# Six banks for u*B, the skip product moved, and two units shared out anew in a state space layer

## The chip, the cores and the metric

One Trainium2 chip, 8 of its cores, each with 4 of the 32 images and all the weights. The metric is the device time in microseconds of the slowest core; of several runs the median stands. Profiles are of one execution, on the slowest core (core 5 here).

## What is computed

The reference embeds 16 patches of each image (192 values a token), runs four Mamba layers, and then a mixture of eight experts with two chosen per token. Around the change only the state space part of a layer matters (384 inner channels, 16 states):

```python
dt = softplus(einsum('btr,dr->btd', dt, dtw) + dtb)
A  = -exp(A_log)
dA = exp(einsum('btd,dn->btdn', dt, A))
dBu = (dt * xc)[..., None] * Bs[:, :, None, :]
h = dA_t * h + dBu_t                 # over the tokens t of a sequence
y = einsum('bdn,bn->bd', h, C_t)     # sum over the 16 states
y = ys + xc * Dp                     # the skip term
```

## The kernel before

A core has 64 tokens (4 sequences of 16). Inner channels lie on 128 partitions in three chunks (`C = 3`). The 16 states are cut into 8 units of two states (`NU`), each unit a block of 128 x 384 values. Per layer and unit i there are these steps, and each engine takes its own in an order written out by hand at the top of the file (L54 to L60):

- **D i** on ScalarE (`decay`, L706): the decay exp(dt*A). For units in `DTA_ACT` (0, 4, 7) ScalarE writes it directly, in six instructions of 128 x 60 (L713), one for each state and chunk, with A as the scale. For the others GpSimd first multiplies dt by A (**A i**, `times_A`, L1124), and one instruction of 128 x 360 takes the exponential (L719).
- **B i** on VectorE (`times_B`, L882) for units 0 and 1: u*B into a PSUM bank. For units 2 to 7 TensorE makes u*B, two units at a time (**P j**, `outer_pair`, L459), from transposed u (`u_transposes` L442, copied by ScalarE in **V**, L724) and a diagonal matrix of B.
- **S i** on VectorE (`scan`, L894; the last unit in two halves, L899): the recurrence, from the decay in SBUF and u*B in PSUM, in the order of `SCAN_ORDER`.
- **C i** (`times_C`): the product with C, on GpSimd (L1133, units 0 to 4) or VectorE (L915 and L911, units 5 to 7). GpSimd needs C in SBUF; ScalarE copies it there from PSUM in three groups (**K g**, `C_copy`, L729).
- **Y i** on TensorE (`y_sum`, L494): a unit's products are added up in psY by four matmuls against the identity. The sum starts with the skip term xc*D (`y_skip`, L482). VectorE then gates the sum (`gate_y`, L923).

The u*B results lie in a ring of five PSUM banks (`ring`, L237), taken in turn: psX2, psZ, the second bank of psB, psO, and the first bank of psC, which also holds C for states 0 to 7 until K has copied it. The sixth scan reuses the first scan's bank. On TensorE the order within a layer is: the sums of softplus (L429, L432), the broadcast rows of B (`B_rows`, L465, which wait for GpSimd's split parts BCs), u's transposes, the broadcast rows of C, the skip product, one filler matmul on zeros (`add_zeros`, L549), the pairs, the sums over the units. `B_rows` write the first bank of psB.

Each engine takes its own instructions in order; semaphores count finished steps. Where an instruction has several waits, the others stand ahead of it as instructions of their own.

Of the kernel before, what the change touches and what calls it, by code (L numbers as in the profile page):

```python
# [17 lines left out]
D = 192  # L18
# [5 lines left out]
B = 32  # L24
BC = B // CORES
NTOK = BC * T
C = DI // 128
# [15 lines left out]
CT = C * NTOK  # L43
# [4 lines left out]
NU = (2,) * 8  # L48
UNITS = len(NU)
U0 = tuple(sum(NU[:i]) for i in range(UNITS))  # L50
DTA_ACT = (0, 4, 7)
PE_PAIRS = ((2, 3), (4, 5), (6, 7))
CB_GROUPS = ((0, 1), (2, 3), (4,))
ACT_ORDER = (("D", 0), ("V", 0), ("D", 1), ("D", 3), ("K", 0), ("K", 1), ("D", 2), ("D", 5), ("K", 2), ("D", 4),  # L54
             ("D", 6), ("D", 7))
DVE_ORDER = (("B", 0), ("B", 1), ("S", 0), ("S", 1), ("S", 3), ("S", 2), ("S", 5), ("C", 5), ("S", 4), ("S", 6),
             ("C", 6), ("S", 7), ("C", 7))
POOL_ORDER = (("A", 1), ("A", 3), ("A", 2), ("A", 5), ("C", 0), ("C", 1), ("A", 6), ("C", 3), ("C", 2), ("C", 4))
PE_ORDER = (("P", 0), ("P", 1), ("P", 2), ("Y", 0), ("Y", 1), ("Y", 5), ("Y", 3), ("Y", 2), ("Y", 6), ("Y", 4),
            ("Y", 7))  # L60


def units_of(order, step):
    return [i for s, i in order if s == step]


DTA_POOL = units_of(POOL_ORDER, "A")
B_ORDER, SCAN_ORDER = units_of(DVE_ORDER, "B"), units_of(DVE_ORDER, "S")
P_ORDER, Y_ORDER = units_of(PE_ORDER, "P"), units_of(PE_ORDER, "Y")
NB_DVE = sum(NU[i] for i in B_ORDER)  # L70
NB_PE = (NST - NB_DVE) // 2
HC_DVE, HC_POOL = units_of(DVE_ORDER, "C"), units_of(POOL_ORDER, "C")
DECAY_ORDER, CB_ORDER = units_of(ACT_ORDER, "D"), units_of(ACT_ORDER, "K")
NPOOL = sum(NU[i] for i in HC_POOL)


# [2 lines left out]
CONV_ORDER = ((0, 0), (1, 0), (2, 0), (1, 1), (3, 0), (2, 1), (1, 2), (3, 1), (2, 2), (3, 2))  # L79

SPLIT = SCAN_ORDER[-1]
SCANS = UNITS + NU[SPLIT] - 1
YC_DVE = len(HC_DVE) + NU[SPLIT] - 1
CONV_DVE = units_of(CONV_ORDER, 0)
# [3 lines left out]
BUSY = dict(tok=12, tok_T=1, in_first=2, x_proj=0, abs=2, softplus=0, uT=1, norm=3, in_proj=0, hT=13, logits=2)  # L88
# [5 lines left out]
def tower_program(nc, patches, tok_w, tok_b, in_w, xp_w, dt_w, out_w, lngb, gtok, smalls, a_log,  # L94
# [9 lines left out]
    with ctx:  # L104
# [68 lines left out]
        uT = sb("uT", [128, C, 128])  # L173
# [47 lines left out]
        psC = pb("psC", [128, 2, 512])  # L221

        psX2, psZ = pb("psX2", [128, 512]), pb("psZ", [128, 512])

        psB = pb("psB", [128, 2, 512])

        psY, psO = pb("psY", [128, 512]), pb("psO", [128, 512])
# [6 lines left out]
        y_in = psY[:, 0:CT].rearrange("p (c n) -> p c n", c=C)  # L234
        bT_out = psO[0:NTOK, 0:2 * NB_PE]
        uT_out = psO[:, 0:C * 128].rearrange("p (c n) -> p c n", c=C)
        ring = (psX2, psZ, psB[:, 1, :], psO, psC[:, 0, :])  # L237
        RING = len(ring)
        B_all, C_all = psB.rearrange("p b n -> p (b n)"), psC.rearrange("p b n -> p (b n)")
        NB = 512 // NTOK  # L240

# [11 lines left out]
            return buf[:, U0[i] * CT:(U0[i] + NU[i]) * CT]  # L253

        def dBu(i):
            return ring[SCAN_ORDER.index(i) % RING][:, 0:NU[i] * CT]

        def by_state(ap, i):
            return ap.rearrange("p (n c t) -> p c n t" if i == SPLIT else "p (c n t) -> p c n t", c=C, n=NU[i])
# [22 lines left out]
        B_mm, C_mm, Cb_done = sem("B_mm"), sem("C_mm"), sem("Cb_done")  # L282
# [3 lines left out]
        uB_done, scan_done = sem("uB_done"), sem("scan_done")  # L286
# [25 lines left out]
        with nc.Block() as block:  # L312
# [49 lines left out]
            def _(pe):  # L362
# [63 lines left out]
                def softplus_sum(l):  # L426

                    pe.wait_ge(xabs_done, l + 1)
                    pe.matmul(dt_in, ident[:, :], xabs[:, :, :], start=False, stop=False, skip_group_check=True)  # L429
                    keep_busy(BUSY["softplus"])  # L430
                    pe.wait_ge(lnw_done, l + 1)
                    pe.matmul(dt_in, ident[:, :], lnw[:, :, :], start=False, stop=True,  # L432
                              skip_group_check=True).then_inc(sum_mm, 1)
# [12 lines left out]
                def outer_pair(l, j):  # L446

                    pe.wait_ge(uT_done, l + 1)
                    pe.wait_ge(Bd_done, l + 1)
                    q = max(SCAN_ORDER.index(i) for i in PE_PAIRS[j])  # L450
                    if q >= RING - 1:

                        pe.wait_ge(Cb_done, len(CB_GROUPS) * l + 2)
                    if q >= RING:
                        pe.wait_ge(scan_done, SCANS * l + q - RING + 1)
                    for c in range(C):
                        for h, i in enumerate(PE_PAIRS[j]):
                            rows = slice(h * NTOK, (h + 1) * NTOK)
                            mm = pe.matmul(by_state(dBu(i), i)[:, c, :, :], uT[rows, c, :], Bd[rows, 2 * j:2 * j + 2, :],  # L459
                                           start=True, stop=True, skip_group_check=True)  # L460
                    mm.then_inc(dBu_mm, 1)
# [8 lines left out]
                def B_rows(l):  # L470
                    pe.wait_ge(bc_lo, l + 1)
                    if l == 0:
                        pe.wait_ge(sel_done, 1)
                    broadcasts(B_all, 0, NB_DVE, B_mm)
# [4 lines left out]
                def y_skip(l):  # L479

                    pe.wait_ge(xd_done, l + 1)
                    pe.matmul(psY[:, 0:CT], ident[:, :], xd[:, :, :].rearrange("p c n -> p (c n)"),  # L482
                              start=True, stop=False, skip_group_check=True)
# [62 lines left out]
                def add_zeros(n):  # L546

                    for i in range(n):
                        pe.matmul(psY[:, CT:512], zeros[:, :], zeros[:, 0:1].to_broadcast([128, 512 - CT]), start=False,  # L549
                                  stop=False, skip_group_check=True)  # L550
# [5 lines left out]
                for l in range(LAYERS):  # L556
                    pe.wait_ge(ld_in[l], 16)
                    in_proj_conv(l)
                    in_proj_gate(l)
                    if l == 0:  # L560
                        pe.wait_ge(ld_xp, 32)
                    else:
                        pe.wait_ge(ld_lay[l], LDLAY)
                    keep_busy(BUSY["x_proj"])
                    x_proj(l)
                    if l < LAYERS - 1:
                        gain_rows(l)
                    if l == LAYERS - 1:
                        keep_busy(BUSY["abs"])
                    softplus_sum(l)  # L570
                    B_rows(l)
                    u_transposes(l)
                    C_rows(l)
                    y_skip(l)
                    add_zeros(BUSY["uT"])
                    for step, i in PE_ORDER:
                        dict(P=outer_pair, Y=y_sum)[step](l, i)
                    out_proj(l)
                    if l == LAYERS - 1:
                        residual_transposes()  # L580
                    if l < LAYERS - 1:
                        residual_in(l)
                        keep_busy(BUSY["norm"])
                        norm_out(l)
                        keep_busy(BUSY["in_proj"])
# [88 lines left out]
            def _(act):  # L674
# [31 lines left out]
                def decay(l, i):  # L706

                    if i in DTA_ACT:
                        act.wait_ge(dt_done, l + 1)
# [16 lines left out]
                def C_copy(l, g):  # L726
                    i, n = CB_GROUPS[g][0], sum(NU[j] for j in CB_GROUPS[g])
                    act.wait_ge(C_mm, NST // NB * l + banks_to(CB_GROUPS[g][-1]))
                    act.activation(Cb[:, U0[i]:U0[i] + n, :].rearrange("p n t -> p (n t)"),  # L729
# [47 lines left out]
                for l in range(LAYERS):  # L777
# [6 lines left out]
                    if l < LAYERS - 1:  # L784
                        gain_copy(l)
                    for step, i in ACT_ORDER:
                        dict(D=decay, K=C_copy, V=u_copy)[step](l, i)
# [43 lines left out]
            def _(dve):  # L831
# [42 lines left out]

                def times_B(l, i):
                    n0, n = U0[i], NU[i]
                    q = SCAN_ORDER.index(i)
                    dve.wait_ge(B_mm, l + 1)
                    dve.wait_ge(z_done, l + 1)
                    if q >= RING:  # L880
                        dve.wait_ge(scan_done, SCANS * l + q - RING + 1)
                    dve.tensor_tensor(by_state(dBu(i), i), u[:, :, :].unsqueeze(2).to_broadcast([128, C, n, NTOK]),  # L882
                                      B_all[:, state_cols(n0, n)].rearrange("p (n t) -> p n t", n=n).unsqueeze(1)
                                      .to_broadcast([128, C, n, NTOK]), ALU.mult).then_inc(uB_done, 1)
# [17 lines left out]
                def times_C(l, i):  # L902
                    n0, n = U0[i], NU[i]
                    dve.wait_ge(C_mm, NST // NB * l + banks_to(i))

                    dve.wait_ge(Cb_done, len(CB_GROUPS) * (l + 1))
                    if i == SPLIT:
# [186 lines left out]
            def _(pool):  # L1094
# [33 lines left out]
                def times_C(l, i):  # L1128
                    n = NU[i]
                    pool.wait_ge(scan_done, SCANS * l + SCAN_ORDER.index(i) + 1)  # L1130
                    g = [i in group for group in CB_GROUPS].index(True)
                    pool.wait_ge(Cb_done, len(CB_GROUPS) * l + CB_ORDER.index(g) + 1)
                    pool.tensor_tensor(by_state(unit(hs, i), i), by_state(unit(hs, i), i),  # L1133
# [106 lines left out]
```

## Time and profile before

| | |
|---|---|
| three runs | 131.04, 131.10, 131.28 us; median 131.1 |
| profiled execution | 131.74 us; span of its slowest core 130.0 us |
| spans of the eight cores | 128.2 to 130.0 us |
| granted TensorE clock, mean of a core | 0.996 to 1.000 of full speed |
| busy share of the span | PE 89%, VectorE 64%, ScalarE 52%, GpSimd 42% |
| the chain that ended last, by engine | PE 54%, VectorE 18%, issue 11%, ScalarE 8%, DMA 5% |

Busy shares are means over stages of different kinds. A layer takes some 22.5 us, and of that about 11.8 us from the sum dt (L873) to the gating of y; the change lies in this part. Start times are in us from the start of the span, then follows the duration. Several like instructions in a row stand in one line with their count, and their duration is that from the first start to the last end. In brackets stands the idle time of the engine ahead of a line and what ended it. The ends of matmuls are modelled. "issue" is time in which an engine waited for nothing that the profile shows.

### The profile page before, as it was taken

The numbers are of one execution on the slowest core, as the hardware profiler recorded it, in microseconds if no ns is written. First come the engines' busy times: TensorE is split into PE (matmuls) and PEld (weight loads), VectorE is DVE, ScalarE is ACT, GpSimd is POOL, SyncE is SP. The second block draws the span as 40 slices with busy tenths as digits, with TensorE's granted clock in tenths as the row PEclk, the third lists the DMA queues.
The fourth block names the chain that finished last, engine by engine and source line by source line (L and its number), as shares of the span: only waits on it lengthen the run. The fifth ranks groups of instructions, "written<-read, shape, count | busy, mean of one in ns | idle before, by whom it ended". The sixth has DMA issues, their size and how long they took to land.

```text
span 130.0 us, 2645 instructions; the slowest of 8 cores (128.2 to 130.0 us)
## 1 busy us (share of the span) xinstructions
PE 116.0 (89%) x918; PEld 83.4 (64%) x918; DVE 82.9 (64%) x219; ACT 67.0 (52%) x194; POOL 54.4 (42%) x85
## 2 busy tenths in 40 slices
PE   7989989988898999889899988979998999999970
PEld 2248857975785788588579848747984434647840
DVE  6606479985546999354799936479973569825121
ACT  3004789800776981277698137769802265508101
POOL 4001489934128994413899342489930000000000
PEclk9999999999999999999999999999999999999999
DMA  2975999100029399999999999995000000000000
GB/s 57 249 165 111 234 243 223 51 3 0 3 39 270 60 228 212 241 275 275 253 271 268 249 242 255 239 227 167 4 0 0 5 0 0 0 5 0 0 0 15
DMA packets 8068, 16.70 MB, mean 129 GB/s; under 512 B 1948, under 2 KB 4440, under 8 KB 8056
## 3 DMA queue, kind: packets, MB, share of 16 engines
q1 hardware_dynamic: 7256, 16.22, 51.5%
q10 hardware_dynamic: 800, 0.32, 1.4%
q8 instruction: 7, 0.11, 0.4%
q14 instruction: 5, 0.04, 0.1%
HBM read 16.49 MB, written 0.05 MB: 127 GB/s over the span
## 4 chain that ended last, share of the span: by engine, by line
PE 54%; DVE 18%; issue 11%; ACT 8%; DMA 5%; DVEq 0%; SPq 0%; ACTq 0%
DVE hs L894 12%; PE psY L494 7%; PE psY L636 6%; DMA tokw_sb<-in_tok_w_dram 5%; ACT dA L713 5%; PE psZ L380 4%; PE psO L506 4%; PE psC L380 3%; PE psY L544 3%; PE psX L416 3%; PE psC L616 2%; PE psB L616 2%; DVE hs L915 2%; PE psX L432 2%; PE psB L403 2%
## 5 line engine op out<-in xcount | busy, mean ns | idle before, releaser
L494 PE MATMUL psY<-hs,ident 128*128 128x192 f32 x128 | 23.5, 336 | 1.0 <-DVE hs L915 1.0
L494 PEld LDWEIGHTS psY<-hs,ident 128*128 128x128 f32 x128 | 20.4, 189 | 3.5 <-DVE hs L915 2.2
L713 ACT ACTIVATE dA<-dt,na_sb 128x60 f32<-128x60 f32 x72 | 18.2, 334 | 3.3 <-DVE dt L873 3.3
L1133 POOL TENSOR_TENSOR hs<-hs,Cb 128x384 f32<-128x384 f32 x20 | 19.4, 994 | 0.0
L1124 POOL TENSOR_TENSOR dtA<-dt,na_sb 128x384 f32<-128x384 f32 x20 | 16.6, 851 | 0.7 <-POOL BCs L1107 0.7
L544 PE MATMUL psY<-zeros 128*128 128x512 bf16 x41 | 12.9, 454 | 1.0 <-DVE zeros L955 1.0
L719 ACT ACTIVATE dA<-dtA 128x360 f32<-128x360 f32 x20 | 9.1, 496 | 2.3 <-POOL dtA L1124 2.3
L743 ACT ACTIVATE squares<-psO 64x192 f32<-64x192 f32 x3 | 1.0, 324 | 14.9 <-PE psO L506 14.9
L636 PE MATMUL psY<-wo_sb,hs 128*64 128x192 f32 x96 | 8.5, 329 | 0.0
L544 PEld LDWEIGHTS psY<-zeros 128*128 128x128 bf16 x41 | 4.3, 114 | 5.8 <-issue 3.0
L894 DVE TENSOR_TENSOR_SCAN hs<-dA,psX 128x384 f32<-128x384 f32 x8 | 7.6, 950 | 0.5
L459 PE MATMUL psB<-Bd,uT 64*128 64x128 f32 x48 | 7.5, 289 | 0.0
L636 PEld LDWEIGHTS psY<-wo_sb,hs 128*64 128x64 f32 x96 | 6.6, 137 | 1.3 <-issue 0.5
L894 DVE TENSOR_TENSOR_SCAN hs<-dA,psZ 128x384 f32<-128x384 f32 x8 | 7.4, 927 | 0.0
L804 ACT ACTIVATE dA<-hb 128x384 f32<-128x384 f32 x8 | 4.1, 520 | 6.4 <-DVE hb L1023 6.2
L1158 POOL TENSOR_TENSOR xd<-xc,sm_sb 128x192 f32<-128x192 f32 x4 | 2.0, 510 | 10.7 <-ACT xc L686 10.7
L506 PE MATMUL psO<-outw_sb,yg 128*64 128x192 f32 x24 | 4.6, 330 | 1.6 <-DVE yg L923 1.6
L380 PE MATMUL psZ<-xT,inw_sb 96*128 96x128 f32 x48 | 6.0, 275 | 0.0
L459 PEld LDWEIGHTS psB<-Bd,uT 64*128 64x128 f32 x48 | 5.9, 187 | 0.0
L380 PEld LDWEIGHTS psZ<-xT,inw_sb 96*128 96x128 f32 x48 | 5.7, 192 | 0.0
L850 DVE SCALAR_TENSOR_TENSOR acc<-psC,sm_sb,acc 128x60 f32<-128x60 f32 (+2 forms) x24 | 5.5, 270 | 0.3
L915 DVE TENSOR_TENSOR hs<-hs,psC 128x384 f32<-128x384 f32 x8 | 4.4, 555 | 1.5 <-DVE hs L894 0.5
(187 smaller groups left out, 245.5 us busy)
## 6 DMA issues: line engine op xcount, KB each, us to landing
wo_sb<-in_wo_dram SPq DMA_DIRECT2D x8, 576.0 KB, 16.8
wia_sb<-in_wi_dram SPq DMA_DIRECT2D x8, 288.0 KB, 14.2
inw_sb<-in_in_w_dram SPq DMA_DIRECT2D x3, 576.0 KB, 7.9
bi_sb<-in_bi_dram SPq DMA_DIRECT2D x2, 768.0 KB
wib_sb<-in_wi_dram SPq DMA_DIRECT2D x16, 96.0 KB, 14.9
outw_sb<-in_out_w_dram SPq DMA_DIRECT2D x4, 288.0 KB, 5.8
xpw_sb<-in_xp_w_dram SPq DMA_DIRECT2D x4, 192.0 KB
wia_sb<-in_wi_dram SPq DMA_DIRECT2D x8, 96.0 KB, 14.3
```

The source lines that it names most:

```text
L380: return pe.matmul(dst, inw_sb[:, l % 2, k, e * 128:(e + 1) * 128], xT[:, l, k, :], start=(k == 0), stop=(k == 1))
L459: mm = pe.matmul(by_state(dBu(i), i)[:, c, :, :], uT[rows, c, :], Bd[rows, 2 * j:2 * j + 2, :], start=True, stop=True, skip_group_check=True)
L494: mm = pe.matmul(y_in, ident[:, :], by_state(unit(hs, i), i)[:, :, n, :], start=False, stop=last, skip_group_check=True)
L506: mm = pe.matmul(psO[0:NTOK, 0:D], yg[:, c, :], outw_sb[:, l, c, :], start=(c == 0), stop=(c == C - 1))
L544: pe.matmul(bank[:, :], zeros[:, :], zeros[:, 0:1].to_broadcast([128, 512]), start=True, stop=True)
L636: mm = pe.matmul(down[o * NTOK:(o + 1) * NTOK, :], hgT[:, p % 2, f, o * NTOK:(o + 1) * NTOK], wo_sb[:, 2 * p + o, f, :], start=(p == 0 and ...
L713: a = act.activation(seqs(by_state(unit(dA, i), i)[:, c, n, :])[:, :, 1:T], seqs(dt[:, c, :])[:, :, 1:T], ACT.Exp, scale=na_sb[:, l, c, U0 ...
L719: act.activation(seqs(unit(dA, i))[:, :, 1:T], seqs(unit(dtA, i))[:, :, 1:T], ACT.Exp).then_inc(dA_done, 1)
L894: dve.tensor_tensor_scan(unit(hs, i), unit(dA, i), dBu(i), 0.0, ALU.mult, ALU.add).then_inc(scan_done, 1)
L915: dve.tensor_tensor(by_state(unit(hs, i), i), by_state(unit(hs, i), i), C_all[:, state_cols(n0, n)].rearrange("p (n t) -> p n t", n=n).uns ...
L1124: pool.tensor_tensor(by_state(unit(dtA, i), i), dt[:, :, :].unsqueeze(2).to_broadcast([128, C, n, NTOK]), na_sb[:, l, :, n0:n0 + n].unsque ...
L1133: pool.tensor_tensor(by_state(unit(hs, i), i), by_state(unit(hs, i), i), Cb[:, U0[i]:U0[i] + n, :].unsqueeze(1).to_broadcast([128, C, n, N ...
```

## The change

- u*B gets six banks: the first bank of psB, which holds the rows of B until both u*B products of VectorE have read them, comes to the ring. Which scan uses which bank is written out (`SLOTS`, by place in the scan order), and a pair on TensorE waits for exactly what held its two banks before: the products u*B, the copies of C's first bank (`CB_BANK0`, all three groups here), or a scan.
- The skip product moves from behind the rows of C to just behind the softplus sums, and the filler matmul goes.
- ScalarE writes the decays of unit 2 directly too; GpSimd's A 2 goes.
- The product with C of unit 5 moves from VectorE to GpSimd, so the third copy of C takes four states and not two.
- The orders of all four engines are written anew.

```diff
-DTA_ACT = (0, 4, 7)
+DTA_ACT = (0, 2, 4, 7)
-CB_GROUPS = ((0, 1), (2, 3), (4,))
-ACT_ORDER = (("D", 0), ("V", 0), ("D", 1), ("D", 3), ("K", 0), ("K", 1), ("D", 2), ("D", 5), ("K", 2), ("D", 4),
-             ("D", 6), ("D", 7))
-DVE_ORDER = (("B", 0), ("B", 1), ("S", 0), ("S", 1), ("S", 3), ("S", 2), ("S", 5), ("C", 5), ("S", 4), ("S", 6),
-             ("C", 6), ("S", 7), ("C", 7))
-POOL_ORDER = (("A", 1), ("A", 3), ("A", 2), ("A", 5), ("C", 0), ("C", 1), ("A", 6), ("C", 3), ("C", 2), ("C", 4))
-PE_ORDER = (("P", 0), ("P", 1), ("P", 2), ("Y", 0), ("Y", 1), ("Y", 5), ("Y", 3), ("Y", 2), ("Y", 6), ("Y", 4),
+CB_GROUPS = ((0, 1), (2, 3), (4, 5))
+ACT_ORDER = (("D", 0), ("V", 0), ("K", 0), ("D", 1), ("K", 2), ("K", 1), ("D", 3), ("D", 5), ("D", 6), ("D", 2),
+             ("D", 4), ("D", 7))
+DVE_ORDER = (("B", 0), ("B", 1), ("S", 0), ("S", 1), ("S", 3), ("S", 5), ("S", 6), ("S", 2), ("C", 6), ("S", 4),
+             ("S", 7), ("C", 7))
+POOL_ORDER = (("A", 1), ("A", 6), ("A", 3), ("A", 5), ("C", 0), ("C", 1), ("C", 5), ("C", 3), ("C", 2), ("C", 4))
+PE_ORDER = (("P", 0), ("P", 1), ("P", 2), ("Y", 0), ("Y", 1), ("Y", 5), ("Y", 3), ("Y", 6), ("Y", 2), ("Y", 4),
             ("Y", 7))
...
+CB_BANK0 = max(CB_ORDER.index(g) for g, us in enumerate(CB_GROUPS) if U0[us[0]] < 512 // NTOK) + 1
...
+SLOTS = (0, 1, 2, 3, 4, 0, 5, 1)
+SLOT_B, SLOT_C = 4, 5
...
-        ring = (psX2, psZ, psB[:, 1, :], psO, psC[:, 0, :])
-        RING = len(ring)
+        ring = (psX2, psZ, psB[:, 1, :], psO, psB[:, 0, :], psC[:, 0, :])
...
-            return ring[SCAN_ORDER.index(i) % RING][:, 0:NU[i] * CT]
+            return ring[SLOTS[SCAN_ORDER.index(i)]][:, 0:NU[i] * CT]
...
-                    q = max(SCAN_ORDER.index(i) for i in PE_PAIRS[j])
-                    if q >= RING - 1:
-
-                        pe.wait_ge(Cb_done, len(CB_GROUPS) * l + 2)
-                    if q >= RING:
-                        pe.wait_ge(scan_done, SCANS * l + q - RING + 1)
+                    for q in [SCAN_ORDER.index(i) for i in PE_PAIRS[j]]:
+                        if SLOTS[q] == SLOT_B:
+                            pe.wait_ge(uB_done, len(B_ORDER) * (l + 1))
+                        if SLOTS[q] == SLOT_C:
+                            pe.wait_ge(Cb_done, len(CB_GROUPS) * l + CB_BANK0)
+                        if SLOTS[q] in SLOTS[:q]:
+                            pe.wait_ge(scan_done, SCANS * l + SLOTS.index(SLOTS[q]) + 1)
...
                     softplus_sum(l)
+                    y_skip(l)
                     B_rows(l)
                     u_transposes(l)
                     C_rows(l)
-                    y_skip(l)
-                    add_zeros(BUSY["uT"])
...
-                    q = SCAN_ORDER.index(i)
                     dve.wait_ge(B_mm, l + 1)
                     dve.wait_ge(z_done, l + 1)
-                    if q >= RING:
-                        dve.wait_ge(scan_done, SCANS * l + q - RING + 1)
```

## Rows read from the trace of the kernel before

**Rows 1.** The chain of waits, first and third layer: start us, us, what.

```profile
26.63 0.46 issue
...
72.28 0.04 issue
72.33 0.56 DVE hs L915
...
72.94 2.23 PE psY L494 x12
```

**Rows 2.** Timeline of VectorE, third layer: S0, S1, S3, S2, S5, C5, S4, S7.

```profile
65.33 0.95 DVE L894 TENSOR_TENSOR_SCAN hs<-dA,psX 128x384 f32<-128x384 f32 x1
66.20 0.93 DVE L894 TENSOR_TENSOR_SCAN hs<-dA,psZ 128x384 f32<-128x384 f32 x1
67.16 0.95 DVE L894 TENSOR_TENSOR_SCAN hs<-dA,psB 128x384 f32<-128x384 f32 x1
68.03 0.93 DVE L894 TENSOR_TENSOR_SCAN hs<-dA,psO 128x384 f32<-128x384 f32 x1
68.87 0.93 DVE L894 TENSOR_TENSOR_SCAN hs<-dA,psC 128x384 f32<-128x384 f32 x1
69.93 0.55 DVE L915 TENSOR_TENSOR hs<-hs,psC 128x384 f32<-128x384 f32 x1
70.41 0.95 DVE L894 TENSOR_TENSOR_SCAN hs<-dA,psX 128x384 f32<-128x384 f32 x1
...
72.80 0.99 DVE L899 TENSOR_TENSOR_SCAN hs<-dA,psB 128x192 f32<-128x192 f32 x2
```

**Rows 3.** Timeline of ScalarE, third layer: D0, V, D1 with D3, K0 with K1.

```profile
63.77 1.53 ACT L713 ACTIVATE dA<-dt,na_sb 128x60 f32<-128x60 f32 x6 [0.93 <-DVE dt L873]
65.20 0.47 ACT L724 ACTIVATE uT<-psO 128x384 f32<-128x384 f32 x1
65.57 0.88 ACT L719 ACTIVATE dA<-dtA 128x360 f32<-128x360 f32 x2
66.36 0.63 ACT L729 ACTIVATE Cb<-psC 128x256 f32<-128x256 f32 x2
```

**Rows 4.** Groups by line and shape, 60 to 79 us: busy us, mean ns | idle before.

```profile
L1133 POOL TENSOR_TENSOR hs<-hs,Cb 128x384 f32<-128x384 f32 x5 | 4.9, 1000 | 0.0
...
L719 ACT ACTIVATE dA<-dtA 128x360 f32<-128x360 f32 x5 | 2.3, 496 | 0.6 <-POOL dtA L1124 0.6
...
L729 ACT ACTIVATE Cb<-psC 128x256 f32<-128x256 f32 x2 | 0.6, 366 | 0.0
```

**Rows 5.** Timeline of GpSimd, third layer: four A; C0, C1; C3, C2, C4.

```profile
63.87 3.32 POOL L1124 TENSOR_TENSOR dtA<-dt,na_sb 128x384 f32<-128x384 f32 x4 [0.17 <-POOL BCs L1107]
67.15 1.95 POOL L1133 TENSOR_TENSOR hs<-hs,Cb 128x384 f32<-128x384 f32 x2
...
69.85 2.92 POOL L1133 TENSOR_TENSOR hs<-hs,Cb 128x384 f32<-128x384 f32 x3
```

**Rows 6.** Timeline of TensorE, third layer: B rows, y_skip, P0's ends, P1, P2, last Y.

```profile
63.75 0.29 PE L465 MATMUL psB<-BCs,selb 128*128 128x64 bf16 x4 [0.48 <-POOL BCs L1107]
...
65.47 0.57 PE L482 MATMUL psY<-xd,ident 128*128 128x192 f32 x2
...
66.11 0.37 PE L459 MATMUL psB<-Bd,uT 64*128 64x128 f32 x1
...
66.77 0.27 PE L459 MATMUL psB<-Bd,uT 64*128 64x128 f32 x1
...
67.25 0.37 PE L459 MATMUL psC<-Bd,uT 64*128 64x128 f32 x1
...
68.27 0.37 PE L459 MATMUL psB<-Bd,uT 64*128 64x128 f32 x1
...
73.69 1.46 PE L494 MATMUL psY<-hs,ident 128*128 128x192 f32 x8
```

**Rows 7.** The page's granted TensorE clock in 40 slices, in tenths (9: 90% or more).

```profile
PEclk9999999999999999999999999999999999999999
```

## The prediction

> **What bounds the kernel now.** I read four views in turn: the chain of waits, then the timelines of the third layer by engine, then the grouped durations, then TensorE's own timeline. Three layers of four are alike, and the first differs in one place.
>
> In the chain, a layer's state space part ends with C6 on VectorE (72.33, 0.56 long) and then twelve matmuls L494 in 2.23, which end at 75.17 [rows 1]. The reader is to see that the last matmuls wait for one late product and then run without a stop. In the first layer the same C6 is preceded by 0.46 in which VectorE waits for nothing that the profile shows, where the third layer has 0.04 [rows 1]. That is 0.42 us paid once.
>
> Behind C6 stands VectorE: from S0 (65.33) scans and products follow each other almost without a gap. A scan that reads psX2 or psB takes 0.95 and the next starts 0.87 after it; one from psZ, psO or psC takes 0.93, with the next 0.84 after it (68.03 to 68.87) [rows 2]. S5 is followed by C5, its own product, so C5 starts 1.06 after S5 and S4 another 0.48 later [rows 2]. Removing C5 therefore offers 1.06 + 0.48 - 0.84 = 0.70, and putting S2 between S6 and C6 about 0.2 more: 0.9 a layer, if VectorE alone set the end. The other engines decide how much of it arrives.
>
> **The change, part by part** (times on the third layer's clock).
>
> *ScalarE.* D0 starts at 63.77 and ends at 65.30; V0 follows 1.43 after D0's start, the next one 0.37 later [rows 3]. Two decays from dtA take 0.88 with 0.496 each, so a step is 0.39; two copies K take 0.63 with 0.366 each, a step of 0.26 [rows 3, 4]. In the new order: K0 65.57, D1 65.83 to 66.33, K2 66.22, K1 66.48 to 66.85, D3 66.74 to 67.24, D5 67.22 (its input A5 ends at 67.19 [rows 5]) to 67.72, D6 67.61 to 68.11, D2 68.00, D4 69.43 to 70.96, D7 70.86 to 72.39. Writing unit 2 directly costs 1.43 - 0.39 = 1.04 more here and saves GpSimd one A. K2, now four states wide, costs about 0.1 more. VectorE's order covers both, except that K0 ahead of D1 delays S1: D1 ends at 66.33 and not 0.26 earlier.
>
> *VectorE and TensorE.* S0 came 0.03 after D0's end [rows 2, 3], so S1 starts at 66.36 and not 66.20. P0 started at 66.11 [rows 6]; now unit 2 lies in S0's bank, so P0 waits for S0's end (66.28). P2's first matmul came 0.15 after the scan it waited for (S3's end at 68.11, 68.27) [rows 2, 6], so P0 starts at 66.43, takes 0.93 as before (66.11 to 66.77 + 0.27) and ends at 67.36; S3 follows 0.12 later, as it did [rows 2, 6], at 67.48, 0.32 later than now. Behind the waiting P0 stand P1, P2 and the Y units in TensorE's queue, and S3 waits for it on VectorE, with all later scans behind. P1 needs K1 (66.85), P2 needs S1 and both u*B products: all there early, so I let both run behind P0 at its pace, 0.67 each, ending at 68.04 and 68.71. Then VectorE runs at its own pace: S5 68.35, S6 69.19, S2 70.06 (D2 is there at 69.53), C6 70.93, S4 71.41 to 72.34, S7 from 72.42 (D7's end; 72.80 now). S6 reads a bank not used for a scan so far, psB's first; I give it the 0.95 of psB's second.
>
> *GpSimd.* Four A end at 67.19 as now [rows 5]; C0 and C1 follow at 67.15 and 68.11. C5 waits for S5 (end 69.28); hand-overs between engines took from 0.05 (C6 to TensorE) to 0.12 (P0 to S3) [rows 1, 2, 6], and I take 0.1: C5 69.38, C3 70.35, C2 71.32 with steps of 0.97 (2.92 less 1.95 [rows 5]). C4 waits for S4: 72.44 to 73.44, after 72.77 today [rows 4, 5]. What a product costs is 0.55 on VectorE and 1.00 on GpSimd [rows 2, 4], so the move of C5 adds 0.45 of engine time a layer. The Trainium skill, page "GPSIMD Engine Reference", section "Engine selection", speaks against it: elementwise products of two tensors belong on VectorE, GpSimd being about twice as slow. The trace agrees with that ratio (1.8); by the rule alone the sum would be an estimated 4 x 0.45 = 1.8 us slower, 132.9. By the rows GpSimd's ten operations, all ready, would end at 67.15 + 5 x 0.97 + 1.00 = 73.00, earlier than S4 lets it: not its pace sets the end but S4.
>
> *The end of a layer.* The last eight matmuls of L494 take 1.46 when the engine does not stop ahead of them, and the twelve 2.23, so the first four after a stop take 0.77; four in a run take 0.65 (steps of 0.16). Eight from a stop: 1.46 + 0.1 = 1.56 [rows 1, 6]. Y4 starts 0.05 after C4, 73.49, and Y4 with Y7 ends at 75.05. Now it is 75.17: **0.12 a layer is gained**, 0.48 in four. Of VectorE's 0.9, 0.32 goes into the later S3 and 0.17 into S7's wait for D7; of the 0.38 by which S7 still comes earlier little arrives, as the end now hangs on C4, and S4 ahead of it is VectorE's seventh scan and not its sixth.
>
> *Skip product and filler.* y_skip (0.57 for its two matmuls) goes into the 0.48 in which TensorE waits for BCs ahead of the B rows [rows 6]. At worst the B rows come 0.09 later; they end at 64.04 now, and two products u*B, of some 0.55 each like C5, fit between 64.13 and S0's start at 65.33, which waits for D0 anyway: nothing, with D0 as cover; what is over 0.1 would delay S0. The filler add_zeros goes out of a stretch where TensorE would now wait for S0: nothing. No transfer is moved, and no queue that issues one.
>
> *The first layer's stop.* It stands ahead of an instruction whose data are there, so it may belong to the place in VectorE's list of instructions. Counting two products u*B, then scans and products with a wait ahead of each, the place of C6 is taken by the first half of S7. VectorE can read ahead to there once S6 has ended (70.14), and S7 is due at 72.42: 0.46 fits under S2, C6 and S4. **0.42 is gained once**; without that cover it stays.
>
> **The sum.** 0.48 + 0.42 = 0.9. The profiled execution took 131.74 (span 130.0 and 1.7 around it) and would take 130.84; it stands 0.64 above the median of the runs shown, 131.1, which goes to **130.2**.
>
> **The rivals.**
> 1. *The stop stays*, because it belongs to an operation or lands on another uncovered instruction. For: no row names its cause. Against: three layers run the same operations without it. Then 0.48 alone: 130.6.
> 2. *The tail gives nothing*: a pair comes 0.12 late, or a hand-over adds up, and the stop stays too. 131.1. For: 0.12 is the length of one hand-over.
> 3. *Slower: GpSimd's last product falls behind.* Place: C4, behind S4. P1's first matmul now comes 0.48 after P0's last start (66.77 to 67.25 [rows 6]). If that gap belongs to a pair's waits and not to K1 (whose end, 66.99, is 0.26 ahead of it [rows 3]), P1 and P2 keep it: P0's last start 67.09, P1 67.57 to 68.50, S5 68.62; P2 68.71 to 69.64, S6 69.76, 0.57 later than above. C4, on the slower engine, and Y4 move with it: 0.45 a layer slower than now, 1.8, less the 0.42: 132.5. It decides from a slip of S6 of 0.22 ((0.48 + 0.42) / 4). Against: P1 waited for K1 and P2 for S3, so neither gap shows what ready waits cost, and L494's units follow each other with their waits at the pace of single matmuls. The page above stands beside this one, as it makes the engine that C5 goes to the last.
> 4. *More than forecast*: P0 starts sooner and S4 is no limit. Then C3 (ends 71.35) sets it: five units from 71.40 take 0.77 + 4 x 0.65, and 0.16 until the last matmul's end, 3.53, end 74.93: 0.24 a layer, 129.7.
>
> A fall of TensorE's clock, with the filler gone and 0.76 us of waiting from V0's end (65.67 [rows 3]) to P0, would cost far more; but the granted clock is at nine tenths or more of full speed in all forty slices [rows 7], waits of 0.48 among them, and I give it nothing.
>
> **How the numbers follow.** Forecast 0.52 (own range 129.8 to 130.5), rival 1 0.16, rival 2 0.14, rival 3 0.13, rival 4 0.05. The range takes in rivals 4, 1 and 2 and leaves rival 3 out: 129.7 to 131.1. The bound of 0.2%, 0.26 us, about what a measurement of this kernel can tell from no change, lies at 130.84 and 131.36: forecast, rival 4 and nearly all of rival 1 (0.14) and a little of rival 2 (0.02) are faster, 0.73; 0.14 lie within; rival 3, 0.13, is slower.
>
> **What would show it.** Right: P0 begins about 0.15 after S0's end; S3 about 0.3 later than now against dt; P1 and P2 follow without a gap; C4 begins at S4's end, with the chain running S4, C4, Y4, Y7; the 0.46 gone from the first layer's chain. Wrong: a gap ahead of P1 or P2, D7 or D2 on the chain, a new stretch without a cause in another layer, or S6 from psB's first bank longer than 0.95.

## The result, and the profile after

Five runs of the changed kernel have a median of 130.17 us, against 131.12 before; the ratio is 0.9914 with a 95% interval of 0.9894 to 0.9934, so 1.1 us less (0.9 to 1.4). One of its runs took 139.28 us, with a granted TensorE clock of 0.86 to 0.96 on the cores of one die against 0.99 to 1.00 on the other; it is left out of the ratio, and the other four have a median of 130.11. The profiled execution took 130.05 us, with a span of 128.3 on its slowest core.

The first sum dt comes up to 1.7 us later on one core than on another of the same execution (16.0 to 17.7 us from the start before), so lengths inside the trace tell more than spans. From the first layer's sum dt to the last instruction of VectorE, core 5 took 109.91 us before and 108.70 now: 1.21 less. I call a layer's length the time from the start of dt to the start of the gating of y. Before it was 12.23 in the first layer and 11.82 in the others; now it is 11.62 in all four. The rest of a layer stayed as long as it was.

The chain of waits of the changed kernel, third layer (start us, us, what):

```profile
62.07 0.32 DVE dt L875
...
68.04 1.01 POOL hs L1132
69.05 0.04 issue
69.09 0.92 PE psY L497 x4
...
70.04 3.62 PE psY L497 x20
73.69 0.37 DVE yg L922 x2
```

VectorE's scans and products have left the chain [rows 1]. GpSimd's C5 (68.04) lets the four matmuls of Y5 go, and then 20 matmuls, from Y3 on, stand in one line up to the gating. They are not quite one run: the first matmul of Y4 starts at 72.10, 0.07 after C4's end, and the next one 0.25 later, where the others follow each other after 0.16. The three that start anew in this layer (67.32, 69.09, 70.04) have such a long first step too, 0.27 each.

VectorE in the same layer (timeline; S0, S1, S3, S5, S6, S2, C6, S4, S7):

```profile
64.01 0.95 DVE L893 TENSOR_TENSOR_SCAN hs<-dA,psX 128x384 f32<-128x384 f32 x1
65.05 0.95 DVE L893 TENSOR_TENSOR_SCAN hs<-dA,psZ 128x384 f32<-128x384 f32 x1
66.16 0.95 DVE L893 TENSOR_TENSOR_SCAN hs<-dA,psB 128x384 f32<-128x384 f32 x1 [0.15 <-PE psB L462]
67.03 0.93 DVE L893 TENSOR_TENSOR_SCAN hs<-dA,psO 128x384 f32<-128x384 f32 x1
67.88 0.93 DVE L893 TENSOR_TENSOR_SCAN hs<-dA,psB 128x384 f32<-128x384 f32 x1
68.72 0.93 DVE L893 TENSOR_TENSOR_SCAN hs<-dA,psX 128x384 f32<-128x384 f32 x1
69.56 0.53 DVE L914 TENSOR_TENSOR hs<-hs,psC 128x384 f32<-128x384 f32 x1
70.01 0.94 DVE L893 TENSOR_TENSOR_SCAN hs<-dA,psC 128x384 f32<-128x384 f32 x1
71.08 1.00 DVE L898 TENSOR_TENSOR_SCAN hs<-dA,psZ 128x192 f32<-128x192 f32 x2
```

This answers to [rows 2]. S3 stands 4.09 after dt and not 3.78: it waits for TensorE. Behind it the scans up to S2 run in steps of 0.84 to 0.87, and C6 and S4 follow at once. S7 starts 1.07 after S4, just behind the end of its decay D7 (71.04 in ScalarE's timeline).

TensorE (timeline; skip product, B rows, P0's first and last matmul, the last of P2, the sums over the units) and GpSimd (four A; C0 and C1; C5, C3, C2, C4):

```profile
61.80 0.49 PE L485 MATMUL psY<-xd,ident 128*128 128x192 f32 x2
62.45 0.29 PE L468 MATMUL psB<-BCs,selb 128*128 128x64 bf16 x4 [0.16 <-POOL BCs L1106]
...
65.11 0.34 PE L462 MATMUL psX<-Bd,uT 64*128 64x128 f32 x1 [0.80 <-DVE hs L893]
...
65.78 0.27 PE L462 MATMUL psB<-Bd,uT 64*128 64x128 f32 x1
...
67.12 0.27 PE L462 MATMUL psZ<-Bd,uT 64*128 64x128 f32 x1
67.32 1.57 PE L497 MATMUL psY<-hs,ident 128*128 128x192 f32 x8
69.09 4.56 PE L497 MATMUL psY<-hs,ident 128*128 128x192 f32 x24 [0.20 <-POOL hs L1132]
```

```profile
62.56 3.32 POOL L1123 TENSOR_TENSOR dtA<-dt,na_sb 128x384 f32<-128x384 f32 x4 [0.17 <-POOL BCs L1106]
65.84 1.96 POOL L1132 TENSOR_TENSOR hs<-hs,Cb 128x384 f32<-128x384 f32 x2
68.04 3.99 POOL L1132 TENSOR_TENSOR hs<-hs,Cb 128x384 f32<-128x384 f32 x4 [0.23 <-DVE hs L893]
```

P0 comes 0.15 after S0's end (64.96), and P0, P1, P2 follow each other without a gap: 2.28 from 65.11 to the end of P2 at 67.39. The B rows come 0.38 after dt began, 0.37 before: the skip product in front of them cost nothing. GpSimd waits 0.23 for S5 and then runs its last four products almost without a stop. These rows answer to [rows 5, 6].

In the first layer VectorE's timeline now shows S4 and S7 without a stop ahead of them:

```profile
25.18 0.95 DVE L893 TENSOR_TENSOR_SCAN hs<-dA,psC 128x384 f32<-128x384 f32 x1
26.25 1.00 DVE L898 TENSOR_TENSOR_SCAN hs<-dA,psZ 128x192 f32<-128x192 f32 x2
```

S7 starts 9.00 after dt (17.25), as in the third layer (71.08 - 62.07 = 9.01). The 0.46 of [rows 1] is gone.

### The profile page after: what moved, and what is told of

The parts are those of the page before. It is cut to its first block, busy times and chain, and to the rows that moved or that the text cites. A ratio compares the mean times of both kernels' runs of the same rounds, so it can differ in the third digit from the quotient of the medians.

```text
span 128.3 us, 2649 instructions; the slowest of 8 cores (126.7 to 128.3 us)
## 1 busy us (share of the span) xinstructions
PE 114.3 (89%) x914; PEld 82.9 (65%) x914; DVE 81.0 (63%) x215; ACT 71.4 (56%) x214; POOL 55.4 (43%) x85
## 4 chain that ended last, share of the span: by engine, by line
PE 62%; POOL 13%; issue 10%; DMA 5%; DVE 4%; ACT 3%; SPq 0%; POOLq 0%; DVEq 0%; ACTq 0%
PE psY L497 14%; POOL hs L1132 7%; PE psY L638 6%; POOL dtA L1123 6%; DMA tokw_sb<-in_tok_w_dram 5%; PE psZ L382 4%; PE psO L509 4%; PE psC L382 3%; PE psY L547 3%; PE psX L418 3%; PE psB L618 2%; PE psC L618 2%; PE psX L434 2%; PE psB L405 2%; PE psX L629 1%
## 5 line engine op out<-in xcount | busy, mean ns | idle before, releaser
L715 ACT ACTIVATE dA<-dt,na_sb 128x60 f32<-128x60 f32 x96 | 23.4, 330 | 3.3 <-DVE dt L875 3.3
L497 PE MATMUL psY<-hs,ident 128*128 128x192 f32 x128 | 24.4, 338 | 1.0 <-POOL hs L1132 0.8
L1132 POOL TENSOR_TENSOR hs<-hs,Cb 128x384 f32<-128x384 f32 x24 | 23.5, 998 | 1.3 <-DVE hs L893 1.0
L1123 POOL TENSOR_TENSOR dtA<-dt,na_sb 128x384 f32<-128x384 f32 x16 | 13.3, 857 | 0.7 <-POOL BCs L1106 0.7
L893 DVE TENSOR_TENSOR_SCAN hs<-dA,psB 128x384 f32<-128x384 f32 x8 | 7.5, 940 | 0.6 <-PE psB L462 0.6
L721 ACT ACTIVATE dA<-dtA 128x360 f32<-128x360 f32 x16 | 7.4, 497 | 0.0
L462 PE MATMUL psB<-Bd,uT 64*128 64x128 f32 x48 | 7.0, 280 | 0.0
L1157 POOL TENSOR_TENSOR xd<-xc,sm_sb 128x192 f32<-128x192 f32 x4 | 2.0, 510 | 11.2 <-ACT xc L688 11.2
L462 PE MATMUL psX<-Bd,uT 64*128 64x128 f32 x24 | 3.6, 284 | 3.2 <-DVE hs L893 3.2
```

Source lines behind the costliest of these rows:

```text
L497: mm = pe.matmul(y_in, ident[:, :], by_state(unit(hs, i), i)[:, :, n, :], start=False, stop=last, skip_group_check=True)
L715: a = act.activation(seqs(by_state(unit(dA, i), i)[:, c, n, :])[:, :, 1:T], seqs(dt[:, c, :])[:, :, 1:T], ACT.Exp, scale=na_sb[:, l, c, U0 ...
L721: act.activation(seqs(unit(dA, i))[:, :, 1:T], seqs(unit(dtA, i))[:, :, 1:T], ACT.Exp).then_inc(dA_done, 1)
L893: dve.tensor_tensor_scan(unit(hs, i), unit(dA, i), dBu(i), 0.0, ALU.mult, ALU.add).then_inc(scan_done, 1)
L1123: pool.tensor_tensor(by_state(unit(dtA, i), i), dt[:, :, :].unsqueeze(2).to_broadcast([128, C, n, NTOK]), na_sb[:, l, :, n0:n0 + n].unsque ...
```

## The experiments

My theory had three parts: S3's wait for P0, and so for S0's bank, holds all that follows; the end of a layer is set by S4, C4 and eight matmuls, or as closely by C3 and the run of 20; the first layer's stop belongs to a place in VectorE's list of instructions. Lengths of layers are from the third layer of the slowest core, if no other is named.

**x1_slots: P0 without the wait for S0.**

```diff
-SLOTS = (0, 1, 2, 3, 4, 0, 5, 1)
+SLOTS = (0, 1, 2, 3, 0, 4, 5, 1)
```

> The changed kernel with unit 2 in psB's first bank and unit 6 in psX2 (SLOTS 0,1,2,3,0,4,5,1), so that P0 no longer waits for S0. My theory: S3 is late because P0 waits for S0, and everything behind S3 (S5, C5, C3, and S4, C4) moves with it. Then P0 starts right after the copy of u (about 0.05 after V0's end, 0.7 earlier), S3 starts when D3 and S1 allow it, about 0.18 earlier than in the changed kernel, and the length of a layer from the sum dt to the gating of y goes from 11.62 to about 11.44: 0.7 us in four layers, about 129.4. Rival (the wait is covered, GpSimd's own pace or ScalarE's decays set the end): 11.62 stays, no change.

Measured: 129.16 us, ratio to the kernel before 0.9838 (0.9806 to 0.9869), against 0.9914 for the change itself; a layer takes 11.45 (61.74 to 73.19). TensorE's and VectorE's timelines (P0; S1, S3) and the chain's last run:

```profile
64.09 0.94 PE L462 MATMUL psB<-Bd,uT 64*128 64x128 f32 x12
```

```profile
64.72 0.95 DVE L893 TENSOR_TENSOR_SCAN hs<-dA,psZ 128x384 f32<-128x384 f32 x1
65.66 0.95 DVE L893 TENSOR_TENSOR_SCAN hs<-dA,psB 128x384 f32<-128x384 f32 x1
```

```profile
69.54 3.62 PE psY L497 x20
```

S3 starts 3.92 after dt, 0.17 earlier than in the changed kernel, and the run of 20 starts 0.17 earlier too (7.80 and 7.97 after dt). So the changed kernel paid 0.17 a layer for S0's bank, and the rival, a covered wait, falls.

**x2_c3_first: which of the two routes ends a layer.**

```diff
-... ("C", 1), ("C", 5), ("C", 3), ("C", 2), ("C", 4))
+... ("C", 1), ("C", 3), ("C", 5), ("C", 2), ("C", 4))
-... ("Y", 1), ("Y", 5), ("Y", 3), ("Y", 6), ...
+... ("Y", 1), ("Y", 3), ("Y", 5), ("Y", 6), ...
```

> The changed kernel with GpSimd's C3 ahead of C5 and Y3 ahead of Y5; all else as it is. Two routes to a layer's end stand within 0.02 us of each other in the trace of the changed kernel: C3's end and then 20 matmuls in a run, and S4, C4, Y4, Y7. Theory A (both tie): C3 ends about 1 us earlier, the run of 20 is broken, and the end stays where S4, C4 and eight matmuls put it: 11.61, no change. Theory B (the route through C3 alone sets the end): the sum over units ends earlier, by up to 0.3 us a layer, 11.3.

Measured, in one run: 130.66 us; a layer takes 11.61 (62.69 to 74.30), as theory A has it. GpSimd's timeline and the chain:

```profile
66.45 4.88 POOL L1132 TENSOR_TENSOR hs<-hs,Cb 128x384 f32<-128x384 f32 x5
71.65 0.99 POOL L1132 TENSOR_TENSOR hs<-hs,Cb 128x384 f32<-128x384 f32 x1 [0.31 <-DVE hs L893]
```

```profile
71.65 1.00 POOL hs L1132
72.70 1.58 PE psY L497 x8
```

GpSimd runs five products without a stop, has 0.31 to spare, and then waits for S4. C4 and eight matmuls end the layer at the same time as in the changed kernel. So the route by S4 and C4 is enough for the whole length, and theory B falls. How long the route by C3 is by itself this run does not tell, but x5_a2_back and x7_slots_decays below do: there C4 ends 0.2 before Y4 starts, and the last 20 matmuls take 3.53 and not 3.62. From 70.04 that gives an estimated 73.57 in the changed kernel, 0.09 before the end that it had. C4 arrived there just when Y4's turn came, and the new start cost the 0.09. The two routes are nearly equal, and the one by C4 sets the end.

**x3_c5_vector: C5 back on VectorE.**

```diff
-... ("S", 6), ("S", 2), ("C", 6), ("S", 4), ...
+... ("S", 6), ("C", 5), ("S", 2), ("C", 6), ("S", 4), ...
-... ("C", 1), ("C", 5), ("C", 3), ...                      # GpSimd
+... ("C", 1), ("C", 3), ...
-CB_GROUPS = ((0, 1), (2, 3), (4, 5))
+CB_GROUPS = ((0, 1), (2, 3), (4,))
```

> The changed kernel with the product C5 back on VectorE, behind S6 (third copy of C two states wide again). My theory: C5's 0.47 step pushes S2, C6, S4 and S7 back; S4 then ends about 0.47 later, C4 and eight matmuls follow it, and a layer takes about 12.09 (from 11.62), 1.9 us in four: about 132, slower than the kernel before. Rival (GpSimd, the slower engine for a product, sets the end): GpSimd has a product less, its C3 starts 0.9 earlier, and a layer takes 11.62 or less.

Measured: 131.74 us, ratio 1.0037 (1.0013 to 1.0061): slower than before. A layer takes 12.09 (63.21 to 75.30). GpSimd's timeline (C2, C4) and TensorE's:

```profile
71.33 1.00 POOL L1132 TENSOR_TENSOR hs<-hs,Cb 128x384 f32<-128x384 f32 x1 [1.44 <-DVE hs L893]
72.64 1.00 POOL L1132 TENSOR_TENSOR hs<-hs,Cb 128x384 f32<-128x384 f32 x1 [0.31 <-DVE hs L893]
```

```profile
73.69 1.57 PE L497 MATMUL psY<-hs,ident 128*128 128x192 f32 x8 [0.38 <-POOL hs L1132]
```

GpSimd stands idle 1.44 and 0.31 for VectorE, and TensorE 0.38 for C4. S4 ends 0.47 later than in the changed kernel. A product that costs 0.53 on VectorE costs the layer 0.47 there, while on GpSimd its 1.00 lies in time that GpSimd would wait. The Trainium skill, page "GPSIMD Engine Reference", section "Engine selection", would keep it on VectorE, as GpSimd is about twice as slow for operations with two inputs. The ratio agrees with the trace (1.9), but here the kernel that keeps this product on VectorE is the slower one.

**x5_a2_back: unit 2's decay by way of GpSimd again.**

```diff
-DTA_ACT = (0, 2, 4, 7)
+DTA_ACT = (0, 4, 7)
-POOL_ORDER = (("A", 1), ("A", 6), ("A", 3), ("A", 5), ...
+POOL_ORDER = (("A", 1), ("A", 6), ("A", 3), ("A", 5), ("A", 2), ...
```

> The changed kernel with unit 2's decay taken by way of GpSimd again (A2 behind A5; DTA_ACT 0, 4, 7). ScalarE is relieved of 1.04 us a layer, GpSimd gets 0.83 more ahead of its six products. My theory: with six products GpSimd is filled from its first A to C5 but for 0.23; C5 then starts 0.54 later than in the changed kernel, C3 and the run of 20 matmuls follow: a layer takes about 12.16 and not 11.62, about 132.2 in all. Rival (ScalarE's longer list holds S4 or S7 and so the end): with D2 by one instruction D4 and D7 come 1 us earlier and a layer takes less than 11.62.

Measured: 131.62 us, ratio 1.0045 (1.0026 to 1.0064); a layer takes 12.04 (63.30 to 75.34). GpSimd's and TensorE's timelines and the chain's last run:

```profile
67.86 5.78 POOL L1132 TENSOR_TENSOR hs<-hs,Cb 128x384 f32<-128x384 f32 x6
```

```profile
68.91 6.39 PE L497 MATMUL psY<-hs,ident 128*128 128x192 f32 x32 [0.28 <-POOL hs L1132]
```

```profile
71.79 3.53 PE psY L497 x20
```

The way was right and the size 0.12 too large. GpSimd runs without a stop from its first A to C4, and between dt and the gating the chain has only GpSimd and TensorE. The run of 20 starts 8.49 after dt, 0.52 later than in the changed kernel, and takes 3.53, 0.09 less: C4 ends (73.64) before Y4's turn, so Y4's new start falls away, which I had not subtracted. Six products on GpSimd are only affordable because ScalarE took A2 from it.

**x6_skip_back: the skip product and the filler behind the rows of C.** The call of `y_skip(l)` and `add_zeros(BUSY["uT"])` go back behind `C_rows(l)`.

> The changed kernel with the skip product and the filler matmul back behind the rows of C. My theory: TensorE waits for S0 there anyway, so both are covered: a layer takes 11.62 as in the changed kernel. Rival (the moved skip product is part of the gain): P0 starts later, by up to 0.2, and a layer takes up to 11.8.

Measured, in one run: 129.83 us; a layer takes 11.61 (61.86 to 73.47). TensorE still stands 0.25 ahead of P0 (timeline):

```profile
64.90 0.34 PE L462 MATMUL psX<-Bd,uT 64*128 64x128 f32 x1 [0.25 <-DVE hs L894]
```

So this part of the change neither gives nor takes time, as long as P0 waits for S0.

**x4_one_more and x8_twelve_more: the first layer's stop.** In the kernel before, one memset more on VectorE at the start of its list; in the changed kernel, twelve.

```diff
+                dve.memset(cent[:, :], 0.0)
```

```diff
+                for i in range(12):
+                    dve.memset(cent[:, 16 * i:16 * i + 16], 0.0)
```

> The kernel before with one more small memset on VectorE at the start of its list (it writes a tile that is written again before it is read). Theory: the stop of 0.46 in the first layer belongs to a place in VectorE's list of instructions; one instruction more puts it on the wait ahead of C6, which VectorE reads some 2 us before C6 is due, so that the stop is covered: the first layer takes 11.82 and not 12.23, the kernel 0.41 less, about 130.7. Rival (it belongs to the operation C6 of the first layer): 12.23 stays, 131.1.

Measured: the first layer takes 11.82 (16.93 to 28.75), and the chain has 0.05 where it had 0.46:

```profile
25.78 0.05 DVEq L914
25.83 0.05 issue
25.88 0.57 DVE hs L915
```

The time does not show it, against the forecast of 130.7: 131.29 us against 131.26, ratio 1.0008 (0.9983 to 1.0033). From the first dt to VectorE's last instruction core 5 took 109.57, 0.34 less than before; a stretch between the third and the fourth layer is 0.07 longer (10.80 and 10.73). The spans do show most of it: over the 12 runs their mean is 128.54 and over the 23 runs of the kernel before, made beside them, 128.80, but the slowest cores differ by 0.16 only. Why the time of the slowest core stayed is open.

> The changed kernel with twelve small memsets more on VectorE at the start of its list (they write a tile that is written again before it is read). Counted from the place of C6 in the kernel before, the stop of 0.46 should then stand on the first layer's S3, which VectorE reads only when P0 has ended and which nothing covers. Theory (a place in the list): S3 starts about 0.4 later in the first layer alone, which takes about 12.0; the other three 11.62. Rival (the stop went with C5's leaving, or is bound to C6): all four take 11.62.

Measured, in one run: 130.70 us; the first layer takes 12.05 (17.41 to 29.46), the third 11.62. VectorE's timeline, first layer (S1, S3):

```profile
20.39 0.95 DVE L893 TENSOR_TENSOR_SCAN hs<-dA,psZ 128x384 f32<-128x384 f32 x1
21.93 0.95 DVE L893 TENSOR_TENSOR_SCAN hs<-dA,psB 128x384 f32<-128x384 f32 x1 [0.58 <-ACT dA L721]
```

S3 starts 1.54 after S1 and not 1.11 as in the third layer of the changed kernel. The profile puts the 0.58 down to ScalarE's decay, which had ended 0.63 before S3 began: here the releaser named is not the cause. The stop moved to where counting instructions put it, on every core (12.03 to 12.05). That it belongs to a place in the list is shown. What happens there is not. The Trainium skill, page "Runtime: NRT & Kernel Launch", section "Instruction fetch mechanics", says that an engine's instructions are fetched in blocks and that crossing into the next one is mostly hidden. A stop at a block's end fits it, and 0.43 us of it was not hidden. One more thing in the trace bears on this: in the kernel before, on all eight cores, no transfer of instructions runs during the stop, and one of 8 KB starts 0.64 to 0.67 us after its end, the only one of its queue (q14) in that layer. So no transfer that the trace shows was waited for; that the later one fills a block just left is argued and not shown.

**x7_slots_decays: the parts put together.**

```diff
-SLOTS = (0, 1, 2, 3, 4, 0, 5, 1)
+SLOTS = (0, 1, 2, 3, 5, 4, 0, 1)
-ACT_ORDER = (("D", 0), ("V", 0), ("K", 0), ("D", 1), ("K", 2), ("K", 1), ("D", 3), ("D", 5), ("D", 6), ("D", 2),
+ACT_ORDER = (("D", 0), ("V", 0), ("D", 1), ("D", 3), ("K", 0), ("D", 5), ("K", 1), ("K", 2), ("D", 6), ("D", 2),
-POOL_ORDER = (("A", 1), ("A", 6), ("A", 3), ("A", 5), ...
+POOL_ORDER = (("A", 1), ("A", 3), ("A", 5), ("A", 6), ...
```

> The kernel of x1_slots taken further: unit 2 in psB's first bank, unit 6 in psC's first bank, unit 4 in psX2, so that only the last pair waits for copies of C; ScalarE takes D1 and D3 ahead of the copies (D0 V0 D1 D3 K0 D5 K1 K2 D6 D2 D4 D7) and GpSimd A1 A3 A5 A6. My theory: S1 and S3 then start at VectorE's own pace (S3 0.4 earlier than in the changed kernel), C5 stands ready when GpSimd has done C1, and GpSimd's six products run without a stop: a layer takes about 11.34, 0.1 less than x1_slots, about 128.8. Rival (VectorE's chain of scans still sets the end): S5 comes 0.23 earlier than in x1_slots and the layer gets shorter by the same, 11.2. Second rival (D7 or S7 sets the end): no change against x1_slots, 11.44.

Measured: 128.35 us, ratio 0.9793 (0.9769 to 0.9816), the best of all here; a layer takes 11.25 (60.92 to 72.17). Timelines of GpSimd, TensorE and VectorE (S7), and the chain's last run:

```profile
64.69 5.78 POOL L1132 TENSOR_TENSOR hs<-hs,Cb 128x384 f32<-128x384 f32 x6
```

```profile
66.04 6.09 PE L497 MATMUL psY<-hs,ident 128*128 128x192 f32 x32
```

```profile
69.84 1.00 DVE L898 TENSOR_TENSOR_SCAN hs<-dA,psZ 128x192 f32<-128x192 f32 x2 [0.46 <-ACT dA L715]
```

```profile
68.61 3.53 PE psY L497 x20
```

S3 starts 3.66 after dt, 0.43 earlier than in the changed kernel, and GpSimd's six products run without a stop, as expected. S5 ends 0.25 before C5 starts, so VectorE's scans do not set the end, though 11.25 stands nearer to that first rival's 11.2 than to my 11.34. The layer lost 0.2 against x1_slots and not 0.1: the run of 20 starts 0.1 earlier (7.69 and 7.80 after dt), and the rest is again Y4's new start, as the last 20 take 3.53 here and 3.62 there. VectorE now waits 0.46 for D7 without harm. What each of the three edits gives by itself was not tried.

## Why the prediction was right

The forecast was 130.2 and the median 130.17, but one term was too small, and the time of the runs hid that: an agreement to 0.03 is partly luck.

- *S3's delay.* Said: P0 0.15 after S0, ending at 67.36, S3 at 67.48. Taken to the new clock (dt 1.31 earlier): 66.05 and 66.17; measured 66.05 and 66.16. P1 and P2 followed at P0's pace, so the waits that stand ahead of a pair cost nothing when they are met. That was rival 3's point, and it fell.
- *The first layer's stop.* Said: 0.42 gained, since its place falls under S2, C6 and S4. Measured 0.41, and both shifts of the list bear the reason out, one of them by bringing the stop back.
- *Skip product and filler.* Said: nothing; measured nothing.
- *GpSimd.* Said: not its pace, but S5 and S4, hold it. C5 waited 0.23 for S5. C4's wait is too short for the timeline to show it, but it started (71.03) 0.08 after S4's end.
- *The end of a layer: the term that was mis-sized.* Said 0.12 a layer, measured 0.20. I took 0.1 for hand-overs to GpSimd that took 0.08 each, 0.87 for the steps behind the scans of psB's first bank and psX2, which took 0.84 here, and 0.48 for C6, which took 0.45. So S4 ended at 70.95 and not 71.03, and C4 started at 71.03 and not 71.13. The 0.87 came from a wrong reading of [rows 2]: I put a scan's length down to its bank, but it goes with waiting (last section). The path was right: the end hangs on S4, C4, Y4 and Y7 (x2_c3_first, with x5_a2_back and x7_slots_decays). The profile's chain shows C3 and 20 matmuls instead, because TensorE has no gap ahead of Y4; that route, rival 4's, is an estimated 0.09 shorter.
- *The sum.* Said 0.9; inside the trace it is 1.21 (0.41 + 4 x 0.20). The medians differ by 0.95 and the ratio says 1.1 (0.9 to 1.4). What lies ahead of the first dt differs between cores by more than 1 us and is in every time. Over all runs of x1_slots, x3_c5_vector, x5_a2_back and x7_slots_decays, the mean span of a core moved against the kernel before by -1.96, +0.63, +0.47 and -2.79; their traces, from the first dt to VectorE's last instruction, say -1.93, +0.65, +0.47 and -2.70. All four have the 0.41 of the first layer in them, so it does reach the spans.

## What to carry to other kernels

Which bank a result takes decides whom its producer waits for: give a recycled bank to the pair that runs last, not to the one that runs first. A product moved to the slower engine pays where that engine waits anyway, and only with the work that made it late taken off (x3_c5_vector and x5_a2_back each gave back more than the whole gain of a layer). When several engines stand within a tenth of a microsecond of each other, work out every route to the end, as the chain shows just one, and here not the one that set it.

## What was not expected of the hardware

A stop of 0.43 us sits at a fixed place in VectorE's list of instructions and can be moved by memsets of no use: in two of the four places where it came to lie (in the changed kernel and in x4_one_more) it cost almost nothing, in the other two 0.41 and 0.43. Scans of the same shape (128 x 384) took 0.95 or 0.93 with steps of 0.87 or 0.84, and not by the bank they read: S1 from psZ took 0.95 in the changed kernel and 0.93 before, S2 from psX2 0.93. What it goes with, the traces show: in all ten of them, on all cores and in all layers, the 864 scans that had to wait took 0.952 to 0.956, with the next scan 0.87 later, and the 1056 that started straight behind another scan (0.08 before its end) took 0.924 to 0.931, with 0.84 to the next. Why is not shown.
